# An attention scoring kernel: the PE sums of two 32-user blocks as two groups of 25 matmuls, a step apart, in place of one group of 50

## The chip, the cores and the metric

The kernel runs on all 8 cores of one Trainium2 chip. Each core takes 512 of the 4096 users, and the cores exchange nothing. The time is the device time in microseconds of the slowest core. The kernel before took 266.5 us (median of 3 runs, 266.16 to 267.0).

## The reference

For each user there are 200 clicked items and one news item, each a vector of 64 numbers. A small network scores every click against the news item, the clicks are summed with these scores as weights, and a second small network turns the sum and the news item into one number.

```python
sub = news[:, None, :] - user_click
emb = jnp.concatenate([user_click, sub, news_b], axis=-1)
h = _bn(emb, ...)                                  # batch norm, 192 features
h = relu(einsum('btf,fh->bth', h, att_W1) + b1)    # 192 -> 128, "layer 1"
h = relu(einsum('bth,hk->btk', h, att_W2) + b2)    # 128 -> 64,  "layer 2"
ai = sigmoid(einsum('btk,ko->bto', h, att_W3) + b3)  # 64 -> 1,  "layer 3"
user = jnp.sum(ai * user_click, axis=1)            # the weighted sum
x = concatenate([user, news], axis=-1)             # batch norm, 128 -> 200 -> 80 -> 1
```

## The kernel before

All of it is float32. A core's 512 users are taken in quads of four. Two quads make a pair, and the main loop (`for m in range(STEPS_M)`, 67 steps) does one pair in each step: TensorE (PE) runs layer 2 for the pair of two steps ago (`second`, L463, half of it at a time) and, woven between its halves, layer 1 for the pair of this step (`first`, L443). One matmul of the program shows as two weight loads and two matmul records in the trace, so a step has 20 matmuls and 40 matmul records. ScalarE (ACT, L352 and L364) and VectorE (DVE, L649 and L660) each take half of the results out of PSUM with the relu. DVE's L649 empties two of the four banks of `ps_x`; the next step's `first(2m, (0,))` waits for it. Layer 3 (`third`, L492) is done for four pairs at once, every fourth step.

The users stand in seven blocks: three of 128 users and four of 32. When the scores of a block are complete, ACT applies the sigmoid (`third_out`, L373), and the weighted sum over its clicks follows:

- For a block of 128 users DVE does it, a few features in each step (`weigh`, L636, five a step for the third block, which is at work all through the stretch of interest). Its clicks come in chunks of 800 KB through four buffers (L288); SP starts the load of a chunk when DVE has finished with the chunk that holds the buffer. These loads and those of the layer 1 input (L282) stand in one order in SP's queue.
- For a block of 32 users GpSimd (POOL, L322) first spreads the scores into a `picked` tile, in two halves, and then PE does the sum with 50 small matmuls (`sum_up`, L516: weights 128x32, 64 columns each), which add up in one PSUM area. Matmuls 0 to 24 need the first half of `picked`, 25 to 49 the second. ACT copies the result out (L342) in the step after.

The table `sum_up_at` says after which step's other matmuls a sum is issued: block 3 (the first of the 32-user blocks) after step 57, block 4 after step 61, block 5 after step 65. The sum of block 6 stands behind the loop, in the head. Everything is in program order on each engine, with semaphore waits written out; no scheduler reorders it.

Of the kernel before, what the change touches and what calls it, by code (L numbers as in the profile page):

```python
# [62 lines left out]
def attention_head(nc, clicks_T, clicks_d, clicks_t, news_q, news_n, att_params, din_params, out, dims):  # L63
# [24 lines left out]
    BY_PE = [s for s in range(NB) if BLOCK_USERS[s] <= USERS_MM]  # L88
# [7 lines left out]
    PICKS = TP[BY_PE[0]] // TOK_MM  # L96
# [6 lines left out]
    for j in range(NP):  # L103
        if j < NP - THIRD_EVERY:
            m = (j // THIRD_EVERY + 1) * THIRD_EVERY + L2_LAG
        else:
            m = j + L2_LAG + 1
        thirds_at[m].append(j)
    third_ends = [max(m for m in range(STEPS_M) if any(block_of[2 * j] == s for j in thirds_at[m])) for s in range(NB)]
    sum_up_at = {s: min(third_ends[s] + 3, STEPS_M - 1) for s in BY_PE}  # L110
# [4 lines left out]
    m = 0  # L115
    for s in BY_DVE:
        m = max(m, third_ends[s] + 1)
# [27 lines left out]
    with ExitStack() as ctx:  # L145
# [6 lines left out]
        def sem(name):  # L152
            return ctx.enter_context(nc.semaphore(name))
# [57 lines left out]
        pe_loaded = [sem(f"pe_loaded{i}") for i in range(len(BY_PE))]  # L211
# [18 lines left out]
        user_mm, user_out = sem("user_mm"), sem("user_out")  # L230
# [6 lines left out]
        def wait(eng, sem_, n):  # L237

            if n > 0:
                eng.wait_ge(sem_, n)  # L240
# [13 lines left out]
        def sums_by_pe(s):  # L254

            return (ps_x[:, 3, 0:D] if s == BY_PE[-2] else ps_z[:, SUM_AT:SUM_AT + D])
# [9 lines left out]
        def pick_number(s, i):  # L266

            return BY_PE.index(s) * PICKS + i
# [142 lines left out]
        def _(pe):  # L411
# [6 lines left out]
            for j, w in enumerate((w1a, w1b, w1c)):  # L418
                mm = pe.matmul(ps_z[:, 0:1], w[D:P, :], bn_b[D:P, j:j + 1], start=(j == 0), stop=(j == 2))  # L419
# [6 lines left out]
            def first(n, users):  # L426

                if n == 0 and users[0] == 0:
                    pe.wait_ge(wu_ready, 1)
                u = n // UNIT  # L430
                if users[0] == 0:
                    if u == 0:
                        pe.wait_ge(x_first[n], 16)
                    elif n % UNIT == 0:
                        pe.wait_ge(x_loaded[u % X_RING], 16 * (u // X_RING + (u % X_RING > 0)))

                    wait(pe, h1_act_done if n % 2 else h1_dve_done, n // 2)
                cols = slice(users[0] * T, (users[-1] + 1) * T)
                at = (n % UNIT) * TOK
                for h in range(2):  # L440
                    lanes = slice(h * D, (h + 1) * D)
                    for f in (slice(0, F2), slice(F2, F1)):
                        mm = pe.matmul(x_bank(n, h)[f, cols], wu[lanes, f],  # L443
                                       xT[lanes, u % X_RING, at + cols.start:at + cols.stop], start=True, stop=True)
                if users[-1] == 1:
                    mm.then_inc(l1_done, 1)

            def second(j, step):

                if step == 0:  # L450
                    pe.wait_ge(h1_dve_done, j + 1)
                    pe.wait_ge(h1_act_done, j + 1)
                    wait(pe, h2_act_done, j - 1)
                else:

                    pe.wait_ge(l2_half, j + 1)
                for i in range(2):
                    if step == 0 and i == 1:
                        wait(pe, h2_dve_done, j)
                    f = i if step == 0 else 1 - i  # L460
                    rows = slice(f * F2, (f + 1) * F2)
                    for h in range(2):
                        mm = pe.matmul(ps_y[h * F2:(h + 1) * F2, y_bank(j, i), 0:TOK], w2[rows, :],  # L463
                                       h1[rows, (2 * j + i) % H1_RING, h * TOK:(h + 1) * TOK],
                                       start=(step == 0), stop=(step == 1))
                    if step == 1:
                        mm.then_inc(l2_done, 1)
                if step == 0:
                    mm.then_inc(l2_half, 1)

            def third(j):

                n = 2 * j
                pe.wait_ge(h2_act_done, j + 1)
                pe.wait_ge(h2_dve_done, j + 1)
                s = block_of[n]
                if n == FIRST[s]:

                    wait(pe, att_done, s)
                    if s - 1 in BY_PE[:-2]:  # L480
                        pe.wait_ge(user_out, BY_PE.index(s - 1) + 1)

                    if s == 0:
                        pe.wait_ge(din_ready, 2)
                        pe.wait_ge(bias3_done, 1)
                users, parts, tp = BLOCK_USERS[s], PARTS[s], TP[s]
                for i in range(2):
                    for e in range(2):
                        for part in range(parts):
                            lane = lane_of(users, n + i - FIRST[s], 0, e) + part * users  # L490
                            q, at = lane // 32, lane % 32
                            mm = pe.matmul(ps_z[32 * q:32 * q + 32, 0:tp], w3_slide[:, 30 - at:62 - at],  # L492
                                           h2[:, (n + i) % H2_RING, e * T + part * tp:e * T + (part + 1) * tp],
                                           start=(at == 0), stop=(at == 30))
                mm.then_inc(l3_done, 1)
# [6 lines left out]
            for h in range(2):  # L502
                mm = pe.matmul(ps_y[h * F2:(h + 1) * F2, 1, 0:B // 2], w2, by_half[:, h], start=True, stop=True)
            mm.then_inc(g_mm, 1)

            def sum_up(s):

                i = BY_PE.index(s)
                pe.wait_ge(pe_loaded[i], 16)
                wait(pe, user_out, i - 1)  # L510
                for j in range(PICKS):
                    k = pick_number(s, j)
                    pe.wait_ge(pick_done, k + 1)
                    for t in range(j * TOK_MM, (j + 1) * TOK_MM):
                        q, at = t % 4, (t % TOK_MM) * USERS_MM
                        mm = pe.matmul(sums_by_pe(s)[32 * q:32 * q + 32, :], picked[:, k % PICK_RING, at:at + USERS_MM],  # L516
                                       x_pe[:, i, t * D:(t + 1) * D], start=(t < 4), stop=(t >= TP[s] - 4))
                mm.then_inc(user_mm, 1)

            for m in range(STEPS_M):  # L520
                j = m - L2_LAG
                if j == 0:

                    pe.wait_ge(c_done, 1)
                    pe.wait_ge(g_done, 1)
                if 0 <= j < NP:
                    second(j, 0)
                if 0 < m < NP:
                    first(2 * m, (0,))
                if 0 <= j < NP:  # L530
                    second(j, 1)
                if 0 < m < NP:
                    first(2 * m, (1,))
                if m < NP:
                    first(2 * m + 1, (0, 1))
                for j in thirds_at[m]:
                    third(j)
                for s in BY_PE[:-1]:
                    if m == sum_up_at[s]:
                        sum_up(s)  # L540
                if m == HEAD_READY:

                    pe.wait_ge(din_params_loaded, 16)
                    for h in range(2):
                        mm = pe.matmul(ps_z[0:NH, h:h + 1], wd1[:, h * NH:(h + 1) * NH], bn_b[:, 3:4], start=True, stop=True)
                    mm.then_inc(bias_mm, 1)
                    pe.wait_ge(g_lanes_done, 3)
                    for s in range(NB):
                        mm = pe.matmul(ps_z[:, 2 + s:3 + s], g_lanes[:, s, :], w3, start=True, stop=True)  # L549
                    mm.then_inc(z0_mm, 1)  # L550
# [10 lines left out]
            def layer_1(part):  # L561
                pe.wait_ge(userT_out, part + 1)
                for h in range(2):
                    pe.matmul(d1_bank(part, h), wd1s[:, h * NH:(h + 1) * NH], catT[:, HEAD_USERS[part]], start=True, stop=True  # L564
                              ).then_inc(d1_mm, 1)
# [2 lines left out]
            pe.wait_ge(news_n_loaded, 16)  # L568
            pe.wait_ge(din_ready, 2)
            layer_1(0)  # L570
            sum_up(BY_PE[-1])
            user_columns(1)
            layer_1(1)
            for part, at in enumerate(HEAD_USERS):
                for h in range(2):
                    pe.wait_ge(d1_act, 2 * part + h + 1)
                    mm = pe.matmul(ps_x[0:ND2, 2 + part, at], wd2[:, h, :], d1v[:, h, at], start=(h == 0), stop=(h == 1))  # L577
# [206 lines left out]
```

## Time and profile before

| what | value |
|---|---|
| median of 3 runs | 266.5 us |
| the profiled execution | 266.95 us |
| its span, slowest core (core 3) | 265.3 us |
| spans of the 8 cores | 259.6 to 265.3 us |
| PE busy | 247.1 us (93%) |
| DVE busy | 160.3 us (60%) |
| ACT busy | 147.3 us (56%) |
| POOL busy | 12.7 us (5%) |
| granted TensorE clock, slices 6 to 40 of 40 | full (9 in tenths, which is 90% or more) |

Between the span and the profiled execution's own time lie 1.65 us in which no engine runs the kernel's instructions. The busy share of PE says how much of the span it had a matmul in flight, not that it was at its peak: a matmul's end is modelled. "issue" in a row means that the engine waited for nothing that the profile shows. A row "x61" of a matmul counts matmul records, two for each matmul of the program.

### The profile page before, as it was taken

To read this page: it belongs to the slowest core of one execution; us is meant where nothing else is said; L and a number is where in the kernel's file an instruction comes from. 1 tells how busy PE (TensorE), PEld (TensorE's weight loads), DVE (VectorE), ACT (ScalarE), POOL (GpSimd) and SP (SyncE) were. 2 spreads that over 40 slices of the span, in tenths; PEclk is the share of its full clock that TensorE was granted. 3 is DMA by queue.
4 is the path that set the end of the run, shared out by engine and by line. 5 is a ranking of instruction groups with operands and counts; after the bars stand their busy time and mean duration, and the time that the engine had idled before them with its cause. 6 is when DMAs were issued, how large, how long until landed. Compare 5 with 4: busy or idle time off the path is not lost.

```text
span 265.3 us, 10415 instructions; the slowest of 8 cores (259.6 to 265.3 us)
## 1 busy us (share of the span) xinstructions
PE 247.1 (93%) x3918; PEld 140.5 (53%) x3918; DVE 160.3 (60%) x557; ACT 147.3 (56%) x409; POOL 12.7 (5%) x12
## 2 busy tenths in 40 slices
PE   6789999999999998999999999989998978999774
PEld 2246555555555554565555555455555555675541
DVE  2483435343538777686868686748697754975011
ACT  2155557565777566575666575736675633664132
POOL 0000000000000000000000000000000402204040
PEclk9799799999999999999999999999999999999999
DMA  5999199999997878476757576766775251000000
GB/s 150 293 331 298 58 239 306 306 329 332 337 325 209 270 232 257 142 261 235 251 211 264 232 256 242 254 247 251 251 259 175 79 192 50 4 5 2 5 2 0
DMA packets 9633, 53.99 MB, mean 204 GB/s; under 512 B 1073, under 2 KB 1713, under 8 KB 9074
## 3 DMA queue, kind: packets, MB, share of 16 engines
q1 hardware_dynamic: 9586, 53.34, 61.0%
q8 instruction: 33, 0.54, 0.8%
q14 instruction: 14, 0.11, 0.1%
HBM read 53.33 MB, written 0.00 MB: 201 GB/s over the span
## 4 chain that ended last, share of the span: by engine, by line
PE 91%; issue 4%; ACT 2%; DMA 1%; DVE 1%; ACTq 0%; DVEq 0%
PE ps_y L463 37%; PE ps_x L443 37%; PE ps_z L492 10%; PE ps_z L516 2%; DMA pa<-att_params 1%; PE ps_y L564 1%; PE ps_y L424 1%; PE ps_x L516 1%; PE ps_x L577 1%; PE ps_z L549 1%; PE ps_x L558 1%; ACT h L352 1%; ACT L332 0%; PE ps_y L581 0%; PE ps_z L419 0%
## 5 line engine op out<-in xcount | busy, mean ns | idle before, releaser
L463 PE MATMUL ps_y<-h,pa 64*64 64x400 f32 x1024 | 121.6, 510 | 1.6 <-issue 1.3
L443 PE MATMUL ps_x<-xT,wu 64*64 64x200 f32 (+1 forms) x1528 | 118.3, 396 | 1.4 <-ACT h L352 1.0
L352 ACT ACTIVATE h<-ps_x,c 128x200 f32<-128x200 f32 x256 | 88.5, 429 | 25.5 <-PE ps_x L443 25.5
L443 PEld LDWEIGHTS ps_x<-xT,wu 64*64 64x64 f32 x1528 | 64.3, 134 | 57.1 <-issue 55.3
L660 DVE TENSOR_TENSOR h<-ps_y,neg_g 128x400 f32<-128x400 f32 x64 | 36.8, 574 | 78.5 <-PE ps_y L463 77.7
L364 ACT ACTIVATE h<-ps_y,g 128x200 f32<-128x200 f32 x128 | 47.8, 424 | 64.9 <-PE ps_y L463 64.9
L649 DVE TENSOR_TENSOR h<-ps_x,neg_c 128x800 f32<-128x800 f32 x64 | 62.8, 981 | 0.8 <-PE ps_x L443 0.5
L636 DVE SCALAR_TENSOR_TENSOR weighted<-chunk,att 128x200 f32<-128x200 f32 x192 | 59.0, 362 | 0.2 <-issue 0.2
L463 PEld LDWEIGHTS ps_y<-h,pa 64*64 64x64 f32 x1024 | 44.1, 133 | 28.0 <-issue 25.8
L492 PE MATMUL ps_z<-h,w_slide 128*32 128x50 f32 (+1 forms) x896 | 27.1, 264 | 2.6 <-issue 2.6
L492 PEld LDWEIGHTS ps_z<-h,w_slide 128*32 128x32 f32 x896 | 18.2, 109 | 17.2 <-issue 14.3
L322 POOL TENSOR_TENSOR picked<-pd,att 128x800 f32<-128x800 f32 x8 | 12.5, 1559 | 242.2 <-ACT att L373 241.5
L636 DVE DVE_READ_ACCUMULATOR weighted<-chunk,att 128x1 f32 x192 | 15.6, 81 | 0.0
L711 DVE SCALAR_TENSOR_TENSOR h<-h 100x480 f32<-100x480 f32 (+1 forms) x4 | 1.7, 426 | 9.4 <-ACT h L396 9.3
L516 PE MATMUL ps_z<-x_pe,picked 128*32 128x64 f32 x300 | 5.1, 220 | 1.7 <-issue 1.7
L516 PEld LDWEIGHTS ps_z<-x_pe,picked 128*32 128x32 f32 x300 | 4.5, 110 | 3.9 <-issue 3.9
L415 PE MATMUL ps_x<-h 128*128 128x512 f32 x6 | 4.6, 934 | 1.9 <-DVE wn L594 1.9
L373 ACT ACTIVATE att<-ps_z,bias 128x50 f32<-128x50 f32 (+1 forms) x7 | 2.5, 356 | 3.6 <-PE ps_z L492 3.4
L415 PEld LDWEIGHTS ps_x<-h 128*128 128x128 f32 x6 | 1.7, 310 | 3.9 <-issue 3.9
L332 ACT ACT_TABLE_LOAD x1 | 1.3, 1283 | 4.4 <-DVE bn_v L598 4.4
L336 ACT ACTIVATE c<-ps_y,c 128x512 f32<-128x512 f32 x1 | 0.7, 687 | 5.2 <-PE ps_y L424 5.2
L564 PE MATMUL ps_y<-catT,wd1s 128*100 128x480 f32 (+1 forms) x6 | 2.2, 469 | 1.2 <-ACT catT L390 1.2
(64 smaller groups left out, 37.5 us busy)
## 6 DMA issues: line engine op xcount, KB each, us to landing
xT<-clicks_T SPq DMA_DIRECT2D x31, 800.0 KB, 7.0
chunk<-clicks_d SPq DMA_DIRECT2D x24, 800.0 KB, 8.0
x_pe<-clicks_t SPq DMA_DIRECT2D x4, 1600.0 KB, 13.9
xT<-clicks_T SPq DMA_DIRECT2D x4, 200.0 KB, 5.7
pd<-din_params SPq DMA_DIRECT2D x1, 262.5 KB, 9.9
newsT<-news_q SPq DMA_DIRECT2D x1, 256.0 KB, 5.6
pa<-att_params SPq DMA_DIRECT2D x1, 234.0 KB, 3.0
catT<-news_n SPq DMA_DIRECT2D x1, 128.0 KB, 10.1
```

The costliest lines, as they stand in the source:

```text
L322: nc.gpsimd.tensor_tensor(picked[:, k % PICK_RING, :].rearrange("p (t u) -> p t u", u=USERS_MM), sel[USERS_MM].unsqueeze(1).to_broadcast([ ...
L352: ins = act.activation(h1[:, n % H1_RING, at:at + T], x_bank(n, h)[:, e * T:(e + 1) * T], ACT.Relu, bias=c[:, QUAD * n + 2 * h + e:QUAD * ...
L364: ins = act.activation(h2[:, k % H2_RING, e * T:(e + 1) * T], ps_y[:, y_bank(j, 0), e * T:(e + 1) * T], ACT.Relu, bias=g[:, 2 * k + e:2 * ...
L415: pe.matmul(ps_x[:, 3, :], warm[:, 0:P], warm, start=True, stop=True)
L443: mm = pe.matmul(x_bank(n, h)[f, cols], wu[lanes, f], xT[lanes, u % X_RING, at + cols.start:at + cols.stop], start=True, stop=True)
L463: mm = pe.matmul(ps_y[h * F2:(h + 1) * F2, y_bank(j, i), 0:TOK], w2[rows, :], h1[rows, (2 * j + i) % H1_RING, h * TOK:(h + 1) * TOK], star ...
L492: mm = pe.matmul(ps_z[32 * q:32 * q + 32, 0:tp], w3_slide[:, 30 - at:62 - at], h2[:, (n + i) % H2_RING, e * T + part * tp:e * T + (part + ...
L516: mm = pe.matmul(sums_by_pe(s)[32 * q:32 * q + 32, :], picked[:, k % PICK_RING, at:at + USERS_MM], x_pe[:, i, t * D:(t + 1) * D], start=(t ...
L564: pe.matmul(d1_bank(part, h), wd1s[:, h * NH:(h + 1) * NH], catT[:, HEAD_USERS[part]], start=True, stop=True).then_inc(d1_mm, 1)
L636: dve.scalar_tensor_tensor(weighted[:, d % 2, :], chunk[:, k % CHUNK_RING, at:at + T], 1.0, att_of(s), ALU.mult, ALU.mult, accum_out=user[ ...
L649: dve.tensor_tensor(h1[:, n % H1_RING, :].rearrange("p (h e t) -> p h e t", h=2, e=2), ps_x[:, 0:2, 0:TOK].rearrange("p h (e t) -> p h e t ...
L660: dve.tensor_tensor(h2[:, k % H2_RING, :].rearrange("p (e t) -> p e t", e=2), ps_y[:, 1, 0:TOK].rearrange("p (e t) -> p e t", e=2), neg_g[ ...
```

## The change

`sum_up` takes the halves that it is to do, and waits for the block's clicks and for the PSUM area only ahead of the first half. For blocks 3 and 4 the first half (25 matmuls) is issued one step earlier than the second half, which stays where the whole sum was: block 3 has its halves after steps 56 and 57, block 4 after steps 60 and 61. Block 5 has both halves after step 65 and block 6 has both in the head, as before. The number of instructions and of waits is the same.

```diff
-            def sum_up(s):
+            def sum_up(s, picks):
                 i = BY_PE.index(s)
-                pe.wait_ge(pe_loaded[i], 16)
-                wait(pe, user_out, i - 1)
-                for j in range(PICKS):
+                if picks[0] == 0:
+                    pe.wait_ge(pe_loaded[i], 16)
+                    wait(pe, user_out, i - 1)
+                for j in picks:
                     k = pick_number(s, j)
                     pe.wait_ge(pick_done, k + 1)
...
-                mm.then_inc(user_mm, 1)
+                if j == PICKS - 1:
+                    mm.then_inc(user_mm, 1)
...
                 for s in BY_PE[:-1]:
-                    if m == sum_up_at[s]:
-                        sum_up(s)
+                    for j in range(PICKS):
+                        if m == sum_up_at[s] - (PICKS - 1 - j if s < BY_PE[-2] else 0):
+                            sum_up(s, (j,))
...
-            sum_up(BY_PE[-1])
+            sum_up(BY_PE[-1], range(PICKS))
```

On PE, around steps 56 and 57, where block 3's sum stands (`ps_z<-x_pe,picked`; L463 is layer 2, L443 layer 1; L516 has become L517):

```order
@@ -298,10 +298,11 @@
 L443 MATMUL ps_x<-xT,wu 64x200 x4
 L443 MATMUL ps_x<-xT,wu 64x400 x4
-L463 MATMUL ps_y<-h,pa 64x400 x4
-L443 MATMUL ps_x<-xT,wu 64x200 x4
-L463 MATMUL ps_y<-h,pa 64x400 x4
-L443 MATMUL ps_x<-xT,wu 64x200 x4
-L443 MATMUL ps_x<-xT,wu 64x400 x4
-L516 MATMUL ps_z<-x_pe,picked 32x64 x50
+L517 MATMUL ps_z<-x_pe,picked 32x64 x25
```

Here 25 of the 50 matmuls have moved ahead of the whole of step 57; step 57 and the other 25 follow. On PE around steps 60 and 61, where block 4's sum stands, the end of the old rows and the new ones are:

```order
-L443 MATMUL ps_x<-xT,wu 64x400 x4
-L516 MATMUL ps_z<-x_pe,picked 32x64 x50
+L517 MATMUL ps_z<-x_pe,picked 32x64 x25
+L463 MATMUL ps_y<-h,pa 64x400 x4
+L443 MATMUL ps_x<-xT,wu 64x200 x4
+L463 MATMUL ps_y<-h,pa 64x400 x4
+L443 MATMUL ps_x<-xT,wu 64x200 x4
+L443 MATMUL ps_x<-xT,wu 64x400 x4
+L517 MATMUL ps_z<-x_pe,picked 32x64 x25
```

The first 25 now stand ahead of step 61, the second 25 where the 50 ended. The instructions of DVE, ACT, POOL and SP stand in their old order.

## Rows read from the trace of the kernel before

**Rows 1.** The chain that ended last, by engine, from the page.

```profile
PE 91%; issue 4%; ACT 2%; DMA 1%; DVE 1%; ACTq 0%; DVEq 0%
```

**Rows 2.** From the page: queue 8 (packets, MB, share) and a group of line L516.

```profile
q8 instruction: 33, 0.54, 0.8%
...
L516 PE MATMUL ps_z<-x_pe,picked 128*32 128x64 f32 x300 | 5.1, 220 | 1.7 <-issue 1.7
```

**Rows 3.** PE in order of time, steps 57 and 58: start, length, line, records, [idle before].

```profile
210.76 0.95 PE L463 MATMUL ps_y<-h,pa 64*64 64x400 f32 x8
211.72 0.57 PE L443 MATMUL ps_x<-xT,wu 64*64 64x200 f32 x8
...
213.90 1.09 PE L516 MATMUL ps_z<-x_pe,picked 128*32 128x64 f32 x61
216.73 0.76 PE L516 MATMUL ps_z<-x_pe,picked 128*32 128x64 f32 x39 [1.74 <-issue]
217.42 1.15 PE L463 MATMUL ps_y<-h,pa 64*64 64x400 f32 x8
...
219.41 1.22 PE L443 MATMUL ps_x<-xT,wu 64*64 64x200 f32 x16
220.56 0.72 PE L492 MATMUL ps_z<-h,w_slide 128*32 128x50 f32 x42
222.16 1.36 PE L492 MATMUL ps_z<-h,w_slide 128*32 128x50 f32 x86 [0.89 <-issue]
```

**Rows 4.** The two DMA-heavy stretches, core 3, all engines: busy, clock, DMA share, GB/s.

```profile
211.80:215.05 3.25, 3.19 (x93) 2.04 (x93) 3.12 (x15) 2.36 (x9) 0.00 (x0) 1.00 0.77 260
...
217.05:220.10 3.05, 3.05 (x68) 2.21 (x59) 0.33 (x1) 0.62 (x3) 0.00 (x0) 1.00 0.75 274
```

**Rows 5.** DMA queue 8 in 214.28 to 215.31 us, then in 219.70 to 220.62 us.

```profile
q8 instruction: 1, 0.02, 6.1%
...
q8 instruction: 1, 0.02, 6.2%
```

**Rows 6.** SP's queue, 206 to 222 us: the last two chunk loads, merged.

```profile
209.84 5.74 SPq L288 DMA_DIRECT2D chunk<-clicks_d  x2
```

**Rows 7.** DVE in order of time, steps 56 to 58 and 61 to 62.

```profile
210.59 0.98 DVE L649 TENSOR_TENSOR h<-ps_x,neg_c 128x800 f32<-128x800 f32 x1
...
213.63 0.98 DVE L649 TENSOR_TENSOR h<-ps_x,neg_c 128x800 f32<-128x800 f32 x1
...
214.81 0.36 DVE L636 SCALAR_TENSOR_TENSOR weighted<-chunk,att 128x200 f32<-128x200 f32 x1
...
232.41 0.98 DVE L649 TENSOR_TENSOR h<-ps_x,neg_c 128x800 f32<-128x800 f32 x1
...
236.93 0.98 DVE L649 TENSOR_TENSOR h<-ps_x,neg_c 128x800 f32<-128x800 f32 x1
```

**Rows 8.** PE in order of time, steps 61 and 62.

```profile
229.30 1.19 PE L463 MATMUL ps_y<-h,pa 64*64 64x400 f32 x8
230.50 0.57 PE L443 MATMUL ps_x<-xT,wu 64*64 64x200 f32 x8
...
232.68 1.65 PE L516 MATMUL ps_z<-x_pe,picked 128*32 128x64 f32 x100
234.25 0.98 PE L463 MATMUL ps_y<-h,pa 64*64 64x400 f32 x8
234.97 0.59 PE L443 MATMUL ps_x<-xT,wu 64*64 64x200 f32 x8
```

**Rows 9.** POOL in order of time: the `picked` halves of block 4.

```profile
224.15 3.26 POOL L322 TENSOR_TENSOR picked<-pd,att 128x800 f32<-128x800 f32 x2 [15.47 <-ACT att L373]
```

**Rows 10.** Core 0, the chain in order of time, 205 to 222 us.

```profile
211.60 0.92 issue
212.52 0.76 PE ps_z L516 x39
...
217.06 1.71 issue
```

**Rows 11.** Core 0, its second DMA-heavy stretch, columns as in Rows 4.

```profile
213.15:216.40 3.25, 3.25 (x54) 1.99 (x48) 0.84 (x2) 0.97 (x3) 0.00 (x0) 1.00 0.72 252
```

## The prediction, made before the changed kernel was run

> **What bounds the kernel now.** I read the chain of waits first. PE is on it for 91% of the span, and 4% is "issue", time in which PE waited for nothing that the profile shows [rows 1]. So the change, which moves only PE instructions, is on the path, and two things must be read from PE's order of time: what a step costs, and where the "issue" comes from.
>
> A plain step takes 3.04 us (DVE's L649 starts at 210.59 and 213.63) [rows 7]. PE isn't quite full in it: its L443 at 211.72 can't start before DVE's L649 has emptied the banks, at 210.59 + 0.98 = 211.57, and so it stands 0.96 us behind the step's first L463 at 210.76 [rows 3, 7]. Where DVE has been done for long, the same distance is 234.97 - 234.25 = 0.72 us [rows 8]. So a plain step hides about 0.24 us of other PE work put ahead of it, once for each group put there.
>
> The "issue" gaps: block 3's group of 50 (100 records) stops after 61 records, idles 1.74 us, and goes on with the other 39; in the layer 3 group behind it PE stops again after 42 records for 0.89 us [rows 3]. From one stop to the other PE issued 39 + 40 + 42 = 121 matmul records (the 40 are step 58, of which the first and the last row stand), as many weight loads, and the 14 waits that the code has there: 256 instructions. The page counts 33 packets of 0.54 MB in the instruction queue, 16 KB each, so 64 bytes for each of 256 instructions [rows 2]. So PE's code comes in blocks of 256 instructions, and the stops are at block boundaries, where the next block hadn't come. The packet ahead of the first stop starts at 214.28 and ends at 215.31, and PE resumes at 216.73, 1.4 us later; the next starts at 219.70, ends at 220.62, and PE resumes at 222.16, 1.5 us later [rows 3, 5]. Both packets start at the end of a burst that loads a chunk, 211.80 to 215.05 and 217.05 to 220.10 at a DMA share of 0.77 and 0.75 [rows 4]. On core 0 PE resumes at 212.52, the burst begins only then (213.15 to 216.40), and PE stops for 1.71 us at the next boundary [rows 10, 11]. So a code block that is asked for shortly before a burst waits for the burst's end.
>
> The Trainium skill ("Runtime: NRT & Kernel Launch", section "Instruction fetch mechanics") says that code is refilled in blocks of 16 KiB, 256 instructions, and that the cost of crossing a boundary is mostly hidden. The size agrees with the rows above; the 1.74 and 0.89 us don't agree with "mostly hidden" in this stretch. If its rule held at the boundary in layer 3's group, only the gain of block 4 (below) would be left; that is a rival of its own.
>
> **The change part by part.** The sum is made for core 3, the slowest of the profiled execution (span 265.3, own time 266.95 us, which is 0.45 over the median of 266.5).
>
> *Block 4.* Before, one group: L649 goes from 232.41 to 236.93, 4.52 us, which is 1.48 over a plain step [rows 7]. The group itself lasts 234.25 - 232.68 = 1.57 us [rows 8], 0.79 for half. From 1.57 - 0.24 = 1.33 to 1.48 there are 0.15 us, the cost of a switch into the group and back. First half, ahead of step 61: before this step PE's L463 was early, 229.30, and L443 followed 1.20 us later [rows 8], as DVE was late. This leaves 1.20 - 0.72 = 0.48 us of cover: 0.79 + 0.15 - 0.48 = 0.46. Second half, ahead of step 62: 0.79 + 0.15 - 0.24 = 0.70. Together 1.16 against 1.48: **-0.3 us**. If the switch cost nothing extra to hide, the gain is one more cover of 0.48; if the second switch costs 0.3 more than the first, it is zero. No wait for `picked` is added: POOL has both halves by 224.15 + 3.26 = 227.4, and the first half is issued near 229.3 [rows 8, 9]. ACT's copy-out is where it was.
>
> *Block 3, the first stop.* The first half moves ahead of step 57, at about 210.8. The 256 instructions of the block that ends in the sum begin inside step 56, ahead of the place of the insertion (going back 61 records of the sum, 40 of step 57 and their loads and waits leaves about 45 instructions of step 56). So the same instructions run between the two boundaries, in another order; PE reaches the boundary 20 instructions into the second half instead of 61 records into the group. Its next block still comes at 216.73, as the burst before it was set off by SP at 209.84 [rows 6], before anything moved. PE gets there up to 0.1 us sooner and waits so much longer. Behind the stop the same 39 records follow. Term: **0**. If the packet were asked for only some 50 to 100 instructions into the block, and so earlier now, some of the 1.74 us could come back.
>
> *Block 3, the second stop.* Here something is late next. The first half delays step 57 by 0.79 + 0.15 - 0.24 = 0.70 us, and with it DVE's five L636 behind L649. The second of these (at 214.81) frees the buffer, and the last chunk load follows at 209.84 + 5.74 - 0.33, the length of one issue, near 215.25 [rows 6, 7]; its burst ran from 217.05. Now load and burst come 0.70 later, to about 217.75 to 220.8, while PE still resumes and asks for its next code block at 216.73. On core 0 a burst that began 213.15 - 212.52 = 0.63 us after the resumption held the packet back [rows 10, 11]; on core 3 this distance grows from 0.32 to 1.02. I take it that the packet still waits for the end of the burst: it comes 0.70 later, PE resumes at 222.86 and the gap of 0.89 grows to 1.59: **+0.7 us**. The bounds: -0.89, if the packet slips in ahead of the burst and the stop is gone; +1.4, below.
>
> Sum: -0.3 + 0 + 0.7 = +0.4 us, 267.35 us against 266.95 of the profiled execution, **266.9 us** against the median of 266.5. Behind step 62 nothing changes but by shifting.
>
> **The rivals.**
>
> *The second stop doesn't grow.* The packet isn't bound to the burst, or the core that ends last has slack there. Against it: on two cores the packet or the resumption fits the end of the burst. What is left is block 4: 266.5 - 0.3 = 266.2 us.
>
> *The packet gets ahead of the burst.* The distance from resumption to burst is now 1.0 us on core 3, over the 0.63 at which core 0 still lost. Then the stop of 0.89 goes: 266.5 - 0.3 - 0.9 = 265.3 us.
>
> *The split lets the code keep up, and the first stop goes.* 50 short matmuls no longer stand in a row, so a block lasts longer. For it: the two stops are both in groups of short matmuls [rows 3]. Against it: the block holds the same 256 instructions. It would give 266.5 - 0.3 - 1.7 = 264.5 us.
>
> *Slower: the burst slides by more than the group.* From issue to burst core 3 took 211.80 - 209.84 = 2.0 and 217.05 - 215.25 = 1.8 us [rows 4, 6], so this delay isn't fixed. If the later load is held up for as much again as the group moves it, the packet comes 1.4 us later: 266.5 - 0.3 + 1.4 = 267.6 us. It decides slower from a slip of 1.1 us on.
>
> *Half of it isn't done.* Blocks 5 and 6 keep their groups of 50, so nothing of it can show in their stops; this is in the sum already.
>
> **How the numbers follow.** A difference under about 0.3%, 0.8 us, can't be told from no change here. Chances: the forecast (266.9, own range 266.5 to 267.3) 0.45; second stop unchanged (266.2) 0.22; packet ahead of the burst (265.3) 0.11; first stop gone (264.5) 0.04; slower (267.6) 0.18. Faster by over 0.3% is 0.11 + 0.04 = 0.15, within 0.3% is 0.45 + 0.22 = 0.67, slower 0.18. The range 265.3 to 267.8 leaves out the first stop's case and the far side of the slower one.
>
> **What would show it.** In the changed profile: L649 of steps 60 to 62 takes 1.16 us over two plain steps, not 1.48; PE still stops in block 3's sum, now some 10 records into the second half, and resumes about 7.6 us after the block was entered; the last chunk's burst starts later by 0.7 against step 57's place before; the stop in the layer 3 group after step 58 is longer, and its packet starts at the burst's end. Wrong, if the packet starts while the burst runs or ahead of it, if either stop is gone, or if the two small groups together take as long as the one.

## The result, and the profile after

The changed kernel takes 264.56 us (median of 5 runs, 263.62 to 265.86). The ratio to the kernel before, measured with it, is 0.990, with a 95% interval of 0.985 to 0.995: 1.0% faster, which is 2.7 us of 266.5; the two medians, taken at different times, lie 1.9 us apart. In a later comparison on one chip with other kernels it was 0.990 again (0.986 to 0.994). The prediction was 266.9 us, no change that could be told; its range began at 265.3 us. The measured time lies below it. The spans of the 8 cores were 257.8 to 261.9 us.

PE's busy time is what it was, 247.1 us; the idle time went. From the page of the changed kernel, the chain by engine and the group of the sums (now L517):

```profile
PE 92%; issue 3%; ACT 2%; DMA 1%; DVE 1%; ACTq 0%; DVEq 0%
...
L517 PE MATMUL ps_z<-x_pe,picked 128*32 128x64 f32 x300 | 5.5, 221 | 0.0
```

The last column is the point: the 1.7 us of idle time in front of these matmuls [rows 2] are 0.0 now. PE in order of time on its slowest core, core 1, steps 57 to 59 (start, length, line, records):

```profile
210.70 0.97 PE L517 MATMUL ps_z<-x_pe,picked 128*32 128x64 f32 x50
211.60 0.97 PE L463 MATMUL ps_y<-h,pa 64*64 64x400 f32 x8
...
213.41 1.22 PE L443 MATMUL ps_x<-xT,wu 64*64 64x200 f32 x16
214.56 0.97 PE L517 MATMUL ps_z<-x_pe,picked 128*32 128x64 f32 x50
215.46 0.92 PE L463 MATMUL ps_y<-h,pa 64*64 64x400 f32 x8
...
218.39 1.85 PE L492 MATMUL ps_z<-h,w_slide 128*32 128x50 f32 x128
```

Against [rows 3]: the second half of block 3's sum (50 records at 214.56) has no stop in it, and neither has the layer 3 group (128 records at 218.39, before 42 + 86 with 0.89 us between). On all 8 cores both stops are gone; before, the first was 0.8 to 1.9 us on every core and the second 0.6 to 1.7 us on six of them.

The code packets came earlier. These are the rows of the instruction queue in 211.89 to 212.82 us and in 215.48 to 216.69 us of that core (packets, MB, share):

```profile
q8 instruction: 1, 0.02, 6.1%
...
q8 instruction: 1, 0.02, 6.2%
```

And the stretches with the last two chunk loads (columns as in [rows 4]):

```profile
210.04:214.36 4.32, 4.32 (x100) 2.50 (x92) 3.33 (x14) 2.53 (x8) 0.00 (x0) 1.00 0.60 194
...
216.83:219.74 2.91, 2.89 (x125) 1.93 (x121) 2.14 (x7) 1.89 (x6) 0.00 (x0) 1.00 0.86 282
```

The first packet starts in the midst of the first burst and isn't held to its end; the second is through before the second burst begins. Counted from the first instruction of the 256 that end in block 3's sum (the block's entry, in step 56), the first packet starts 1.5 to 3.5 us later on the eight cores, where before it was 4.3 to 5.3 us.

The sum of the gain, slowest core against slowest core: from this entry to the end of the span it was 56.2 us before (from 209.09) and is 53.1 us after (from 208.87). Of these 3.1 us 1.74 and 0.89 are the two stops. Another 0.32 is the difference in a stop that the change doesn't touch, in block 5's sum, which varies from run to run. In the chain of the changed kernel (start, length, what) it is

```profile
246.18 1.06 issue
```

and before, in PE's order of time,

```profile
250.56 0.42 PE L516 MATMUL ps_x<-x_pe,picked 128*32 128x64 f32 x12 [1.38 <-issue]
```

What of the halves of block 4 gained can be read from DVE's L652 (the old L649) of steps 58, 60, 61 and 62:

```profile
218.09 0.98 DVE L652 TENSOR_TENSOR h<-ps_x,neg_c 128x800 f32<-128x800 f32 x1
...
226.07 0.98 DVE L652 TENSOR_TENSOR h<-ps_x,neg_c 128x800 f32<-128x800 f32 x1
...
229.78 0.98 DVE L652 TENSOR_TENSOR h<-ps_x,neg_c 128x800 f32<-128x800 f32 x1
...
233.60 0.98 DVE L652 TENSOR_TENSOR h<-ps_x,neg_c 128x800 f32<-128x800 f32 x1
```

From step 60 to 62 it is 233.60 - 226.07 = 7.53 us; before, 236.93 - 229.37 = 7.56 (step 61's L649 at 232.41 stood 3.04 behind step 60's) [rows 7]. Over the eight cores it is 7.56 us before, and 7.52 to 7.56 on seven and 7.42 on one after. Block 4's split gains next to nothing there.

### The profile page after: what moved, and what is told of

Read it like the earlier page. It is cut to its first block, busy times and chain, and to the rows that moved or that the text cites. A ratio compares the mean times of both kernels' runs of the same rounds, so it can differ in the third digit from the quotient of the medians.

```text
span 261.9 us, 10415 instructions; the slowest of 8 cores (257.8 to 261.9 us)
## 1 busy us (share of the span) xinstructions
PE 247.1 (94%) x3918; PEld 139.9 (53%) x3918; DVE 159.9 (61%) x557; ACT 147.1 (56%) x409; POOL 12.7 (5%) x12
## 4 chain that ended last, share of the span: by engine, by line
PE 92%; issue 3%; ACT 2%; DMA 1%; DVE 1%; ACTq 0%; DVEq 0%
PE ps_y L463 38%; PE ps_x L443 37%; PE ps_z L492 10%; PE ps_z L517 2%; DMA pa<-att_params 1%; PE ps_y L567 1%; PE ps_x L517 1%; PE ps_x L580 1%; PE ps_y L424 1%; PE ps_z L552 1%; PE ps_x L561 1%; ACT h L352 1%; ACT L332 0%; PE ps_y L584 0%; PE ps_y L503 0%
## 5 line engine op out<-in xcount | busy, mean ns | idle before, releaser
L463 PE MATMUL ps_y<-h,pa 64*64 64x400 f32 x1024 | 121.8, 507 | 1.3 <-issue 1.0
L443 PE MATMUL ps_x<-xT,wu 64*64 64x200 f32 (+1 forms) x1528 | 119.2, 393 | 1.6 <-ACT h L352 1.0
L443 PEld LDWEIGHTS ps_x<-xT,wu 64*64 64x64 f32 x1528 | 64.5, 133 | 56.8 <-issue 54.9
L652 DVE TENSOR_TENSOR h<-ps_x,neg_c 128x800 f32<-128x800 f32 x64 | 62.8, 981 | 0.8 <-PE ps_x L443 0.6
L463 PEld LDWEIGHTS ps_y<-h,pa 64*64 64x64 f32 x1024 | 43.6, 132 | 27.6 <-issue 25.5
L517 PEld LDWEIGHTS ps_z<-x_pe,picked 128*32 128x32 f32 x300 | 4.7, 110 | 3.2 <-issue 3.2
L517 PE MATMUL ps_z<-x_pe,picked 128*32 128x64 f32 x300 | 5.5, 221 | 0.0
```

Of the source, the lines that this page charges most:

```text
L443: mm = pe.matmul(x_bank(n, h)[f, cols], wu[lanes, f], xT[lanes, u % X_RING, at + cols.start:at + cols.stop], start=True, stop=True)
L652: dve.tensor_tensor(h1[:, n % H1_RING, :].rearrange("p (h e t) -> p h e t", h=2, e=2), ps_x[:, 0:2, 0:TOK].rearrange("p h (e t) -> p h e t ...
```

## The experiments

Each is compared with the kernel before on the same chip. "First stop" is the one at the end of the block entered in step 56, "second stop" the one a block later; "packet" is the start of the code packet behind the block entered in step 56, counted from this entry. They are read from the traces of all eight cores (a stop under 0.2 us is taken for none).

| kernel | ratio (95% interval) | packet, us | first stop, us | second stop, us |
|---|---|---|---|---|
| before | 1 | 4.3 to 5.3 | 0.8 to 1.9 | 0 to 1.7 |
| the change | 0.990 (0.985 to 0.995) | 1.5 to 3.5 | none | none |
| block 3 split alone | 0.986 (0.982 to 0.991) | 1.7 to 2.8 | none | none |
| block 4 split alone | 0.996 (0.993 to 0.999) | 4.1 to 4.8 | 0.5 to 1.2 | 0.6 to 1.4 |
| whole groups a step earlier | 0.995 (0.992 to 0.998) | 1.7 to 3.1 | 0 to 1.0 | none |
| last two chunk loads left out | 0.991 (0.987 to 0.995) | 3.5 to 3.6 | 0 to 0.4 | none |
| 24 waits at the start | 0.992 (0.988 to 0.995) | 2.4 to 3.9, one core 5.5 | none, one core 1.5 | none, one core 1.2 |

**Which block's split it is.** The condition in the loop was changed to `s == BY_PE[0]` for block 3 alone and to `s == BY_PE[1]` for block 4 alone:

```diff
-                        if m == sum_up_at[s] - (PICKS - 1 - j if s < BY_PE[-2] else 0):
+                        if m == sum_up_at[s] - (PICKS - 1 - j if s == BY_PE[0] else 0):
```

> Block 3's sum is split as in the change, block 4's is one group of 50 as before. Theory A (the code block was asked for late, because the place in the code at which it is asked for lies behind the insertion, and the first half brings that place forward): both stops around steps 57 and 58 (1.74 and 0.89 us on core 3 before) are gone on all cores, and the time is 0.3 us over the change's: about 264.9 us. Theory B (the gain comes from the covers that a step gives to each half, in both blocks alike): half of the gain, about 265.8 us.

> Block 4's sum is split, block 3's is one group of 50 as before. Theory A: the two stops stay as they were before, and only L649 of steps 60 to 62 gets shorter, by about 0.3 us: 266.2 us. Theory B: half of the gain, 265.8 us.

Block 3 alone gives the whole gain (0.986, and the change's 0.990 lies in its interval); both stops are gone on all cores. The 0.3 us that it was expected to lie over the change can't be seen. With block 4 alone they are there as before. The chain of its slowest core, core 1:

```profile
215.95 1.02 PE ps_z L517 x61
216.96 0.64 issue
217.61 0.76 PE ps_z L517 x39
...
221.51 0.65 PE ps_z L492 x42
222.16 0.89 issue
```

The stops stand after the same 61 and 42 records as before [rows 3]. That this kernel came out 0.4% faster all the same, some 1.1 us, is explained by block 4's steps only for a small part: steps 60 to 62 took 7.39 or 7.40 us on six cores and 7.59 on two, against 7.56 before. The first stop was 0.5 to 1.2 us in this one profiled execution, where it was 0.8 to 1.9; why it was shorter stays open. Theory B, equal shares for both blocks, falls.

**Is it the length of a run of short matmuls?** Nothing split, the whole groups of blocks 3 and 4 a step earlier:

```diff
-                        if m == sum_up_at[s] - (PICKS - 1 - j if s < BY_PE[-2] else 0):
+                        if m == sum_up_at[s] - (1 if s < BY_PE[-2] else 0):
```

> Nothing is split: the whole groups of 50 of blocks 3 and 4 are issued one step earlier, after steps 56 and 60. The code block entered in step 56 then ends some 10 instructions behind block 3's group. Theory A: what counts is when PE's sequencer gets to the place at which code is asked for. The packet starts 1.5 to 3 us after the block is entered, as in the change and not 4.3 to 5.3 us after it as before, and a stop of 0.5 to 2 us is left, as PE needs only some 3.5 us for the block. Theory C (it is the run of 50 short matmuls that starves PE, and the packet starts as long after the block's entry as before): a stop of 3 us or more, and a time of 268 us.

The chain of its slowest core, core 2:

```profile
211.30 1.58 PE ps_z L517 x100
...
213.69 1.03 issue
```

The 100 records run through in 1.58 us without a stop, and PE stops only behind them, at the block's end, for 1.03 us here and for 0 to 1.0 us over the cores. The packet starts 1.7 to 3.1 us after the entry, as in the change. So the packet's early start doesn't need the split: it comes with short matmuls standing early in the block. The split then adds a step's time between the packet and the block's end. Theory C's 268 us fall. The gain is half of the change's (0.995 against 0.990); the stop at the block's end is left and smaller ones of 0.3 to 0.5 us are new around block 4's group on most cores.

**What the data bursts do.** My prediction held that they delay the code packets. The order of before, without the last two chunk loads:

```diff
                 for k in chunks_after.get(u, []):
-                    load_chunk(k)
+                    if k < N_CHUNKS - 2:
+                        load_chunk(k)
```

> The order of the kernel before, with the last two chunk loads left out (the weighted sums of the last 16 features of the third block use what the buffers held), so that no data is loaded from step 55 on. Theory D (the data bursts held the code packets back, as my prediction had it): the packet of the block entered in step 56 starts 1.2 to 1.5 us after the entry, and both stops are gone: 264 us. Theory A: the packet is asked for late whether or not data is loaded; it starts 3 us or more after the entry, and a stop is left in block 3's sum, of 0.3 to 1.5 us, while the second one, for which the burst counts, may go.

PE in order of time on its slowest core, core 6:

```profile
211.82 0.57 PE L444 MATMUL ps_x<-xT,wu 64*64 64x200 f32 x8
...
215.46 0.76 PE L517 MATMUL ps_z<-x_pe,picked 128*32 128x64 f32 x39 [0.37 <-issue]
```

Its instruction queue in 212.74 to 213.80 us:

```profile
q8 instruction: 1, 0.02, 7.2%
```

Two stretches, which show that nothing else is moved (columns as in [rows 4]):

```profile
206.45:212.70 6.25, 6.23 (x88) 3.32 (x84) 5.49 (x21) 4.26 (x12) 2.18 (x2) 1.00 0.00 1
212.70:216.50 3.80, 3.43 (x127) 2.37 (x120) 3.31 (x16) 2.30 (x7) 0.00 (x0) 1.00 0.02 4
```

With the DMA engines idle (share 0.00) the packet still waits for 3.5 to 3.6 us after the block's entry, on all cores alike. It isn't that a packet always needs this long from the entry: in the change it started as early as 1.5 us after it. So it isn't asked for at the entry, as my sum had it, but later. The bursts then add to this: before, the packet came 0.7 to 1.8 us later still, and the first stop was 0.8 to 1.9 us where here it is 0.37 us at most. Both theories have a part; the late asking is the one that the change acts on. That a packet is "asked for" at some place is inferred here from the time at which it starts; no row shows the asking itself. The packet starts 0.95 us after PE's L444 of step 57 at 211.82, which waits for DVE.

**Where in the block it is asked for.** 16 waits that are fulfilled at once, at the start of PE's program, shift all block boundaries by 16 instructions. The same kernel without the last two loads, with them:

```diff
                 pe.matmul(ps_x[:, 3, :], warm[:, 0:P], warm, start=True, stop=True)
+            for _ in range(16):
+                pe.wait_ge(zeros_done, 1)
```

> As the kernel before with the last two chunk loads left out (the last 16 features of the third block use what the buffers held), and with 16 waits that are fulfilled at once at the start of PE's program. Without data traffic the packet of the block entered in step 56 started 3.5 us after the entry, 1.0 us after the wait for DVE's L649. Theory A: the place of asking is now ahead of that wait, so the packet starts 1.6 to 2.7 us after the old boundary's place in the work, and the rest of the stop in block 3's sum (0.37 us on three of the cores) is gone. If the place lies at 81 instructions or more into the block, the packet doesn't move.

Core 2, PE in order of time in step 57 (L466 and L446 are the old L463 and L443):

```profile
205.14 1.15 PE L466 MATMUL ps_y<-h,pa 64*64 64x400 f32 x8
206.30 0.57 PE L446 MATMUL ps_x<-xT,wu 64*64 64x200 f32 x8
...
208.48 1.65 PE L519 MATMUL ps_z<-x_pe,picked 128*32 128x64 f32 x100
```

Its instruction queue in 206.29 to 207.30 us:

```profile
q8 instruction: 1, 0.02, 7.9%
```

This kernel was run once only (262.9 us), so its time says nothing and its trace is what counts. Now the packet starts together with this L446, no longer 0.95 us behind it, and the sum of 100 records runs through. It is so on seven of eight cores (0.06 us ahead of this L446 to 0.02 behind it; 0.35 us behind on core 0), against 0.84 to 0.97 us behind it without the 16 waits. Counted from the old boundary's place, the packet starts 2.7 to 2.8 us after it on seven cores and 3.2 on one, at the late end of the expectation or just past it. The wait for DVE in front of L446 is the 65th instruction of the block without the 16 waits and the 81st with them. If a packet starts a fixed time after its asking, the place of asking lies behind 64 instructions and not behind 80: in this block, which is entered in plain steps, about 65 to 80 instructions in, and the packet starts about 1 us after PE's sequencer, which executes the waits and runs ahead of the matmuls, has passed it when no data is in the way. The block entered in step 59, during which no chunk is loaded, agrees: 0.95 us ahead of its packet the sequencer has passed the wait at instruction 46 and not the one at 79, on all cores of the kernel before; with the 24 waits of the next run it has passed the one at 70 and not the one at 103, on seven of eight. In the order of before this place stood just behind the wait for DVE of step 57. In the change, block 3's first half begins at instruction 45, ahead of the place and of that wait, so the sequencer runs over the place inside the first half.

**The same gain with nothing split.** If all depends on where the place of asking lies, shifting it by some instructions must do. The kernel before with 24 such waits:

> The order of the kernel before, nothing split. 24 waits that are fulfilled at once stand at the start of PE's program, where PE waits for parameters anyway, so that every boundary between code blocks falls 24 instructions earlier in the work. Theory A (a code block is asked for when the sequencer passes a place some 64 to 78 instructions into the block before it; in the order of before that place lay just behind the wait for DVE's L649 of step 57): the place now lies ahead of that wait, the packet starts about 2 us earlier relative to step 57, before the chunk's data, and both stops around steps 57 and 58 are gone or under 0.4 us, as in the change, with nothing split: 264.5 to 265.5 us, if the stops elsewhere don't grow. Theory C (it is the run of 50 short matmuls, wherever the boundary lies): the stop in block 3's sum stays, 24 instructions earlier: 266.5 us.

The chain of its core 1, a core of the usual kind (the group of 50 undivided, L518):

```profile
211.25 1.58 PE ps_z L518 x100
...
215.86 1.66 PE ps_z L494 x126
...
233.48 1.16 issue
```

Both stops are gone on seven of eight cores, with the group of 50 in one piece and in its old place. The stop in block 5's sum has gone too, on all cores. But other boundaries now fall badly: on all cores PE stops in layer 3's group after step 62, 0.2 to 1.2 us (the last row above), and on some at the boundaries in steps 56 and 59, 0.3 to 1.0 us. The net is 0.992, which is 264.4 us on the scale of the 266.5, 0.1 us below what was expected, although other stops grew.

**Other groups in halves.** The changed kernel still stops in block 3's layer 3 group after step 54 and in block 5's sum. One run splits the first, one the second, one both:

```diff
+    thirds_at[53], thirds_at[54] = [48, 49], [50, 51]
```

```diff
-                        if m == sum_up_at[s] - (PICKS - 1 - j if s < BY_PE[-2] else 0):
+                        if m == sum_up_at[s] - (PICKS - 1 - j):
```

The second also waits for ACT's last `first_out` ahead of the first half, as block 5's sum lies in a bank of `ps_x`.

> The change, and besides the 64 layer 3 matmuls of block 3, which stand in one group after step 54, in two groups of 32, after steps 53 and 54. The changed kernel still stops in that group, 0.5 to 2.5 us by core. Theory A: the first half brings the place of asking forward by a step, and the stop goes or falls under 0.5 us on the cores on which it isn't held up by data: 263.5 us. Against: the place of asking may lie ahead of the group already, then nothing changes, 264.5 us.

> The change, and besides block 5's sum in two groups of 25, after steps 64 and 65. The changed kernel stops in that group for 0.7 to 1.3 us on every core. Theory A: at that end of the program no data is loaded, and a block lasts too short for its packet whatever the order, as the block asked for 1.0 us ahead needs 0.9 us of transfer and 1.5 us until PE goes on; the 256 instructions stay the same but for the moved half, so the stop only moves: 264.5 us. Theory C (shorter runs of short matmuls let the code keep up): the stop goes, 263.6 us.

The layer 3 group: 0.985 (0.979 to 0.990), against 0.990 for the change, whose interval overlaps, so that a gain in time isn't shown; the stop is gone on two cores and 0.4 to 1.6 us on the others, where the changed kernel had 0.5 to 2.5. Its slowest core, core 3, shows a case in which the halves don't help, here in the chain:

```profile
203.53 1.10 issue
204.62 0.91 PE ps_z L493 x61
...
216.64 0.38 issue
```

The second of these stops is the first stop of before, come back on this core alone, where the packet started 4.1 us after the block's entry.

Block 5's sum: 0.986 (0.979 to 0.992). The stop is gone on all eight cores; core 0 in the chain:

```profile
242.74 0.94 PE ps_x L519 x50
...
246.10 0.77 PE ps_x L519 x50
246.87 0.39 PE ps_z L492 x31
```

Here my own theory A had expected the stop to move and not to go, and theory C was right on the outcome, and for the larger part on the reason. The block that ends in this sum is no longer made of the same work: without its stop it took 2.7 us in the change, and it takes 3.5 to 3.7 us here, as part of the short matmuls now stands ahead of its entry. The packet starts 0.7 to 0.9 us after the entry, where it was 1.1 to 1.2 us (1.8 on one core), so the earlier packet gives some 0.3 us and the longer block 0.8. In block 3's sum it was the other way round: without its stop the block took 5.9 us before and takes 5.8 to 6.1 us after, and the packet came earlier. On one core of this run, core 5, both early stops were back:

```profile
216.44 0.58 issue
...
221.57 1.44 issue
```

There the burst began 1.4 us after the block's entry and the packet 4.15 us after it. So the change isn't proof against data at the wrong moment.

The combination, with two repeats beside it on one chip:

> All groups of short matmuls in halves a step apart: block 3's layer 3 group and the sums of blocks 3, 4 and 5 (the change, and the edits of both runs before together). If each stop is its own matter, the stop in block 5's sum is gone on all cores and the one in block 3's layer 3 group on some, and the time is 1.0 to 1.5 us under the change's. If the cores only wait somewhere else, it is the change's time.

> The changed kernel again, beside the other two on one chip. Both stops around steps 57 and 58 stay gone, a ratio near 0.99 to the kernel before.

> The change with block 5's sum in halves too, again: 0.7 to 1.3 us under the change on the same chip, as the stop in block 5's sum was gone on all cores.

| kernel | median, us | ratio (95% interval) |
|---|---|---|
| all groups in halves | 263.1 | 0.983 (0.980 to 0.987) |
| the change with block 5's sum in halves | 263.7 | 0.985 (0.982 to 0.989) |
| the change | 264.9 | 0.990 (0.986 to 0.994) |

In the repeat of the change both stops around steps 57 and 58 are gone again on all eight cores. Block 5's sum in halves is worth 1.1 us over the change by the medians, near the 0.7 to 1.3 us of its stop, though the two intervals overlap. All groups in halves has the lowest median of this study, 1.8 us under the change's, where 1.0 to 1.5 was expected, and 1.7% under the kernel before. The times don't tell it from the change with block 5's sum in halves (0.983 and 0.985). Its stops in the layer 3 group are 0 to 1.2 us by core. In the chain of its slowest core this is the 0.33 us, and block 5's halves run through:

```profile
203.72 0.33 issue
...
241.81 0.94 PE ps_x L520 x50
...
245.16 0.77 PE ps_x L520 x50
```

## Why the prediction was wrong

**What bounds the kernel: right.** PE's chain, blocks of 256 instructions, and stops at their boundaries are what the change acted on, and the stops' sizes, 1.74 + 0.89 us, are close to the 2.7 us of the gain. All three signs of being wrong that the prediction named came: the packet starts while the burst runs, both stops are gone, and block 4's two small groups cost as much as the one (1.45 against 1.48 us over plain steps, below).

**Block 3, the first stop: the step that failed.** It gave the term 0 with the argument that the same 256 instructions run between the two boundaries. They do, but the stop's end hangs on when the packet is asked for, and this I took to be at the entry of the block or near it. In the block that ends in block 3's sum it is some 65 to 80 instructions in. I named this case in one sentence ("asked for only some 50 to 100 instructions into the block"), and then gave the rival of the vanishing stop 4 in 100 with another mechanism behind it. The row that could have warned me: the stretch from the entry at 209.09 to 211.80, in which nothing was loaded, and yet the packet didn't start until 214.28 [rows 4, 5]. A packet asked for at the entry would have had 2.7 us of idle DMA engines to start in. The measured term is -1.74 on core 3.

**Block 3, the second stop: wrong in sign.** The load did come later relative to step 57, but the packet was asked for so much earlier that it was through before the burst. The term was +0.7 and is -0.89. That a packet waits for a burst's end was read from coincidences: on core 1 of the changed kernel it started 1.9 us into a burst of 4.3 us. Bursts do lengthen the wait, as the run without the loads shows, but they don't bar it to their end.

**Block 4: mis-sized.** The term was -0.3 and came out as 0.0. The cost of a group of 25 matmuls was nearly right: I took 0.79 + 0.15 = 0.94 us with the switch, and the rows of the changed kernel give 211.60 - 210.70 = 0.90 us for 50 records. What was too large is the cover, the part of it that a step hides. The steps with the halves take 229.78 - 226.07 = 3.71 and 233.60 - 229.78 = 3.82 us, 0.67 and 0.78 over a plain step of 3.04, so of 0.90 us only 0.23 and 0.12 were hidden, and not 0.48 and 0.24. With block 4 split alone the first of these steps took 3.57 or 3.58 us on six cores, so the first cover was 0.36 us there. In the change PE was less far ahead of DVE when it came to step 61: the group starts at 226.25, 0.18 us behind step 60's L652, where before the first L463 of step 61 started 0.07 us ahead of step 60's L649 [rows 8]. The 0.48 had been read from that step.

**The rivals.** The one that came nearest, the first stop gone at 264.5 us, has the measured time of 264.56, and lies outside the range that I gave. Against its reason ("a block lasts longer") speak the run with the whole group a step earlier and the one with 24 waits: packets come early with 50 in a row too. Its number was right by luck; in block 5's sum, where I had not used it, its reason holds for the larger part. The Trainium skill's "mostly hidden" ("Runtime: NRT & Kernel Launch", section "Instruction fetch mechanics") holds now at these two boundaries and didn't before; the runs put this down to the order of the instructions in the block and to where its boundaries fall.

**What stays open.** In blocks with short matmuls around a boundary the packet started up to 0.6 us before PE came to the boundary, so 65 to 80 instructions behind it can't be the whole rule there. That the sequencer is far ahead of PE then doesn't explain it either. In the kernel before the packet of the block entered in step 62 starts at 237.33 us on core 3. The wait at instruction 30 of this block (L474) is executed at 237.35, when the matmuls are some 40 instructions behind it: the sequencer's own waits hadn't come to instruction 65. What decides the asking in such blocks isn't known, and neither is what made block 4's split alone 0.4% faster.

## What to carry to other kernels

If an engine stands still inside a row of equal instructions and the profile says "issue", count the instructions between two such stops: where they are 256 or a multiple of it, as here, the engine probably waits for its code. In this kernel two things then counted. The first is when the sequencer got some 65 to 80 instructions into the block before, and whether a wait on another engine or a burst of loads stood just ahead of that place: moving short, wait-free work there, or shifting the boundaries by a few free instructions, made the packet start some 1 to 3 us earlier. The second is how long the work of that block lasts, as in block 5's sum. Neither way is proof against data at the wrong moment. In the seven profiled executions with block 3's sum in halves both stops came back on 2 of 56 cores; with the 24 waits they did on one of eight, and stops appeared in other places.

## What the runs showed of the hardware

- A code packet of 16 KB took 0.9 to 1.4 us from start to end in most cases (up to 1.6 in the two blocks and the kernels of the first table), and PE went on 1.2 to 1.6 us after its end where it had waited for it. With idle DMA engines it started about 1 us after the inferred place of asking. A block of code is so, as an estimate from these, some 3.5 us on its way, while 256 instructions of short matmuls take PE about 2 us at the 1.58 us for 100 records.
- 24 instructions more at the very start of PE's program, at a time when it waits anyway, made this kernel 0.8% faster and moved stops that lie 200 us later.
- A group of 50 short records takes 0.90 us and one of 100 takes 1.57: each group costs some 0.2 us beside its records.
